# A fourth part, low by low, in the stacks of Q and K of a fused attention and feed-forward kernel

### What does this kernel compute?

```python
def attention(query, key, value):                 # (32, 128, 1024) each
    Q = query @ Wq + bq                           # 8 kv heads x 4 groups x 32
    K = key @ Wk + bk                             # 8 heads x 32
    V = value @ Wv + bv
    scores = einsum('bhgqd,bhkd->bhgqk', Q, K) / sqrt(32)
    y = einsum('bhgqk,bhkd->bhgqd', softmax(scores), V)
    return y.reshape(B, S, 1024) @ Wo + bo

x = x + tanh(g_xattn) * attention(layernorm(x), ctx, ctx)
x = x + tanh(g_ffn) * (layernorm(x) @ weight.T + bias + adapters(layernorm(x)))
```

### What does the change do?

Both stacks get a fourth part of 32 rows, so that the matmul also adds the product of the two low parts, and runs over all 128 partitions. The loops over the terms issue one load more for each stack and batch, and the wait counts 8 loads instead of 6.

```diff
-Q_STACK_TERMS = (0, 0, 1)
-K_STACK_TERMS = (0, 1, 0)
-S_ROWS = 3 * DH
+Q_STACK_TERMS = (0, 0, 1, 1)
+K_STACK_TERMS = (0, 1, 0, 1)
...
         if s == 0:
-            need(pe, g.qk_loaded[par], b.uses(2) * 6 * DMA + 6 * DMA)
+            need(pe, g.qk_loaded[par], b.uses(2) * 8 * DMA + 8 * DMA)
         need(pe, g.exp_done, b.n * UNITS + s - 1)
         for j in range(GROUPS):
             mm = nc.tensor.matmul(m.score_ps[s % 2][:, j * P:(j + 1) * P],
-                                  m.q_stack[par][0:S_ROWS, j, s, :],
-                                  m.k_stack[par][0:S_ROWS, r, half, :], start=True, stop=True)
+                                  m.q_stack[par][:, j, s, :],
+                                  m.k_stack[par][:, r, half, :], start=True, stop=True)
```

### Where does the old version spend its time?

The page is one execution under the profiler, slowest core; times in us unless marked ns, Lnnn a source line. Parts: engine busy times, 40 slices in busy tenths (PEclk is TensorE's granted clock), DMA queues, the critical chain, the costliest instruction groups (busy, mean ns, idle before and its releaser), DMA issues.

```text
span 1706.5 us, 33876 instructions
## 1 busy us (share of the span) xinstructions
PE 1670.8 (98%) x11140; PEld 1433.5 (84%) x11140; DVE 946.0 (55%) x1901; ACT 710.9 (42%) x2627; POOL 503.3 (29%) x408
## 2 busy tenths in 40 slices
PE   6899999999999999999999999999999999999999
PEld 5899999999999877777777777777668888888887
DVE  7554444444443466666666666666654444444442
ACT  4122222222222677777777777777621111111110
POOL 4231113111311455555555555555420000000000
PEclk9999999999999999999999999999999999999999
DMA  7755665566556865655555555556532222222221
GB/s 262 235 184 161 205 199 172 160 188 214 164 172 167 266 153 155 156 161 161 149 147 147 147 147 150 156 155 155 157 123 75 74 74 74 74 74 74 74 78 45
DMA packets 155492, 251.08 MB, mean 147 GB/s; under 512 B 18145, under 2 KB 106081, under 8 KB 155458
## 3 DMA queue, kind: packets, MB, share of 16 engines
q1 hardware_dynamic: 155458, 250.63, 50.2%
HBM read 170.86 MB, written 79.72 MB: 147 GB/s over the span
## 4 chain that ended last, share of the span: by engine, by line
PE 94%; DVE 3%; DMA 2%; ACT 1%; issue 0%; SPq 0%; POOL 0%; ACTq 0%; DVEq 0%
PE bank L585 30%; PE bank L644 21%; PE bank L707 21%; PE bank L609 7%; PE bank L598 6%; PE bank L625 4%; PE bank L691 2%; PE bank L678 2%; PE bank L714 1%; PE bank L713 1%; DMA queries<-q_ring_lo 1%; DVE wide_lo L893 0%; ACT probs L812 0%; DMA raw_x<-in_x_t 0%; DMA cT_raw<-in_ctx 0%
## 5 line engine op out<-in xcount | busy, mean ns | idle before, releaser
L812 ACT ACTIVATE probs<-bank,neg_max 128x128 f32<-128x128 f32 x1024 | 362.8, 367 | 190.5 <-DVE neg_max L1041 190.3
L1277 POOL TENSOR_TENSOR probs<-probs,inv_sum 128x512 f32<-128x512 f32 x256 | 266.5, 1041 | 354.6 <-DVE inv_sum L1047 354.6
L585 PE MATMUL bank<-xT_hi,wide_hi 128*128 128x256 f32 x1024 | 293.0, 286 | 7.9 <-DVE q_ring_lo L933 4.3
L585 PE MATMUL bank<-xT_hi,wide_lo 128*128 128x256 f32 x1024 | 291.5, 285 | 0.0
L585 PE MATMUL bank<-xT_lo,wide_hi 128*128 128x256 f32 x1024 | 291.4, 285 | 0.0
L1038 DVE TENSOR_REDUCE row_max<-bank 128x4 f32<-128x512 f32 x256 | 175.7, 686 | 94.4 <-PE bank L598 94.4
L812 ACT ACTIVATION_READ_ACCUMULATOR probs<-bank,neg_max 128x1 f32 x1024 | 208.0, 203 | 0.0
L585 PEld LDWEIGHTS bank<-xT_hi,wide_hi 128*128 128x128 f32 x1024 | 198.3, 194 | 8.7 <-DVE q_ring_lo L933 4.5
L789 ACT ACTIVATE q_ring_hi<-bank,bq_col 128x256 fp32r<-128x256 f32 x128 | 60.6, 475 | 331.9 <-PE bank L585 323.2
L585 PEld LDWEIGHTS bank<-xT_hi,wide_lo 128*128 128x128 f32 x1024 | 198.4, 194 | 0.0
L585 PEld LDWEIGHTS bank<-xT_lo,wide_hi 128*128 128x128 f32 x1024 | 198.3, 194 | 0.0
(11 more groups left out here) (129 smaller groups left out, 3607.7 us busy)
## 6 DMA issues: line engine op xcount, KB each, us to landing
q_stack<-queries SPq DMA_DIRECT2D x96, 512.0 KB, 6.9
cT_raw<-in_ctx SPq DMA_DIRECT2D x32, 512.0 KB, 6.4
x_nat<-in_x SPq DMA_DIRECT2D x32, 512.0 KB, 6.6
raw_x<-in_x_t SPq DMA_DIRECT2D x32, 512.0 KB, 6.9
queries<-q_ring_hi SPq DMA_DIRECT2D x64, 256.0 KB, 2.6
queries<-q_ring_lo SPq DMA_DIRECT2D x64, 256.0 KB, 2.7
raw_x<-in_x SPq DMA_DIRECT2D x32, 512.0 KB, 8.6
attended<-x_out SPq DMA_DIRECT2D x32, 512.0 KB, 8.0
```

What stands on the lines that cost most here:

```text
L585: mm = nc.tensor.matmul(out, weights, data, start=(r == 0), stop=(r == GROUP_MM - 1))
L812: ins = nc.scalar.activation(m.probs[s % 4][:, j, :], m.score_ps[s % 2][:, j * P:(j + 1) * P], ACT.Exp, bias=m.neg_max[:, s, j:j + 1], sca ...
L1277: nc.gpsimd.tensor_tensor(m.probs[s % 4][:, :, :], m.probs[s % 4][:, :, :], m.inv_sum[:, s, :].unsqueeze(2).broadcast_to([P, GROUPS, P]), ...
```

### How long did it take before?

| | before |
|---|---|
| measured, median of 3 | 1706.33 us |
| profiled execution, its time / its span | 1708.32 us / 1706.5 us |
| TensorE matmul busy | 1670.8 us (98%) |
| TensorE weight load busy | 1433.5 us (84%) |
| VectorE / ScalarE / GpSimd busy | 946.0 / 710.9 / 503.3 us |
| DMA: moved, share of the 16 engines | 251.08 MB, 50.2% (queue q1) |
| score matmuls (L598), 1024 | 144.1 us busy, 263 ns each |
| chain that ended last | PE 94%, DVE 3%, DMA 2%; of it the DMA of queries<-q_ring_lo 1% |
| loads of q_stack | 96 of 512 KB, 6.9 us from issue to landing |

### What did the forecast say?

The prediction took TensorE to bound the kernel in the attention stage. It summed 1706 + 54 + 3 to about 1763 us, put the likeliest time at 1760 us for possible absorption, and gave a range of 1728 to 1785 us.

### What happened to the run time?

Change in run time: +2.7%.

After the change the kernel takes 1752.11 us (median of 4 runs, 1749.19 to 1755.47), against 1706.49 us (median of 4 runs, 1704.44 to 1707.49). The ratio is 1.027, with a 95% interval of 1.0249 to 1.029: 45.6 us slower. The profiled execution after has a time of 1749.19 us and a span of 1747.4 us. It is 40.9 us over the span before (1706.5 us), 4.7 us less than the difference of the medians. Executions of one kernel differ by some us, and the longer ones mostly show the lower mean granted clock: the profiled one after had 0.994 and the other three 0.992 or 0.993, the profiled one before had 0.993 and took 1708.32 us, which is above its median.

What follows compares the result with a forecast made beforehand.

Steps and rivals of the forecast that it cites:

- the rows cost nothing: Score matmuls in the attention stage: 128 rows instead of 96 take nothing off TensorE and put nothing on it.
- x lands about 3.0 us later: Load of x, queued behind 640 KB more of Q and K per batch at about 210 GB/s: 3.0 us later.
- x had 1.1 us to spare: Attention stage: x lands at 1016.9 and GpSimd adds the bias at 1017.96, which leaves 1.1 us.
- GpSimd would start the addition 1.9 us late: Bias addition to x on GpSimd: with x landing at 1019.9 it starts 1.9 us late, ahead of the next division.
- the term of 1.8 us a batch, 54 us in all: TensorE in attention: nearly all of the 1.9 us becomes a hole, 1.8 us in each of 30 batches, 54 us.
- a wait of 0.84 us for the division: TensorE's transposes already wait 0.84 us in the weight-load row for GpSimd's division, taken as support for the hole.
- The 3 us at the turn to attention: Turn from projections to attention: a store of Q behind the first stack loads, with 640 KB ahead, adds 3 us.
- 3 us off for absorption: Whole kernel: following units may absorb part of the lateness, so the likeliest time is 1760 instead of about 1763 us.

### Why was the prediction right, and which term was too large?

**The main cause of the 45.6 us is that the added loads make x land too late for GpSimd.** The bias addition to x waits for it and holds up the division of the probabilities behind it, and TensorE's transposes wait for that division, 1.35 us in each of 29 batches, 39.1 us together. The prediction had this path and said 1760 us; measured were 1752.1 us, against 1706.5 us before. With the fourth loads kept but the scores back at 96 rows the kernel took 1750.5 us; with 128 rows but the fourth part loaded for two batches alone it took 1711.9 us; with the whole change and the bias addition moved two units down in GpSimd's order it took 1708.8 us, while the same move in the kernel before took 1705.5 us.

**That the rows cost nothing held.** The prediction took nothing off TensorE and put nothing on it. The change only has the score matmuls read 128 rows instead of 96. Weight loads of the scores take 190 ns with 128 rows and took 192 ns with 96; the score matmuls are busy 142.9 us and were busy 144.1 us. With 128 rows and the old loads an iteration took 20.58 us, against 20.57 us before.

**That x lands about 3.0 us later held.** The sum was 640 KB at 210 GB/s behind which x queues. The landing went from 8.7 to 11.5 us after the issue in the steady batches (those in the middle of the attention stage), 2.8 us, and the issue itself is 0.3 us later; the fourth load of K alone, 128 KB, made the landing 0.6 us later and that of Q alone, 512 KB, 2.4 us. The transfers of the one issuing engine land here in the order of issue: before the change a store issued at 1007.44 landed at 1015.6, the load of x issued at 1008.00 at 1016.9, and the values issued at 1012.12 at 1017.1. The Trainium skill, in "DMA: Bandwidth & Descriptors", section "Queues, rings and completion order", says that each DMA engine takes the descriptors of a ring in order while completion is not strictly in order. These landings agree with the first half, and none of them shows the second.

**That x had 1.1 us to spare, and that GpSimd would start the addition 1.9 us late, held.** On average x had 1.0 us to spare, and GpSimd waits 2.08 us for it. The fourth load of K alone, 0.6 us, stayed within the slack and cost nothing (1705.8 us against 1705.6), and the fourth load of Q alone, 2.4 us, cost 25.8 us (1731.4 us).

**The step that was mis-sized is the term of 1.8 us a batch, 54 us in all.** The prediction said that nearly all of the lateness becomes a hole on TensorE, because the weight-load row already had a wait of 0.84 us for the division. It measured 1.35 us a batch, 39.1 us over 29 batches; the thirtieth has no stack loads ahead of its x. Before the change the division ended at 1021.57 and the transposes started at 1022.17, 0.60 us later, since the eight matmuls with the values began at 1021.17 and TensorE was in them until then. After it the transposes start 0.05 us behind the division. That is a slack of 0.55 us between GpSimd and TensorE. Another 0.18 us lay ahead of the division, for which GpSimd stood idle before the change and doesn't after it. Together they are a second slack of 0.73 us behind the one of x, and 2.08 us of waiting for x leave 1.35 us of hole; with the fourth load of Q alone 1.43 us left 0.70 us. The 0.84 us were no sign of a tight division: with the bias addition moved two units down the weight loads show the same 0.84 us, with another releaser beside them.

**The 3 us at the turn to attention were near.** For the turn from the projections to the attention stage the prediction took 3 us, for a store of Q that has the added stack loads ahead of it. The store frees a ring slot, and TensorE gets a hole of 3.7 us ahead of the first values matmuls and one of 0.6 us before the first scores. With the steady waits gone, by the later bias addition, the whole change still costs 3.3 us beside its control (1708.8 against 1705.5 us); with two batches' fourth loads alone it was 6.2 us by the medians, more than the 4.4 us of new holes in its trace. The difference was not pursued.

The steady 39.1 us and the 4.3 us at the turn make 43.4 us. The two profiled executions, 40.9 us apart, differ by no more than that; of the 45.6 us between the medians 2.2 us are not in these holes and stay open. The prediction had 54 in place of 39, and took 3 us off for absorption by a guess. The absorption was there, but it was the 0.73 us in every batch, 21 us over 29 of them.

### What carries over to other kernels?

Before a transfer is added, look not at its own reader, which here had a whole batch of time, but at what queues behind it on the same engine, and at how much that has to spare: with 0.6 us more to its landing x cost nothing, with 2.8 us more it cost 1.35 us in 29 batches. If the late reader is on an engine that executes in order and isn't the bottleneck, what stands behind it there is what counts; moving that one instruction down by two units won back 43 of 45.6 us. And a wait in the weight-load row doesn't say that the slack is used up: ask when the matmul ahead of it ends.

### What did the runs show of the hardware?

SyncE's own issues took longer with more loads ahead of them. At the turn a store of q_ring_lo took SyncE 0.63 us to issue before the change, and 3.61 us after it. The timeline of SyncE after, start us and length us:

```profile
568.74 0.93 SPq L444 DMA_DIRECT2D values<-values_d  x1
569.71 1.86 SPq L353 DMA_DIRECT2D queries<-q_ring_hi  x1
571.62 3.61 SPq L353 DMA_DIRECT2D queries<-q_ring_lo  x1
```

The same three issues before the change:

```profile
566.69 0.49 SPq L445 DMA_DIRECT2D values<-values_d  x1
567.47 0.55 SPq L354 DMA_DIRECT2D queries<-q_ring_hi  x1
568.06 0.63 SPq L354 DMA_DIRECT2D queries<-q_ring_lo  x1
```

In both kernels the DMA engines were busy throughout at that point (a share of 1.02 from 566 to 569 us before, 1.06 after), so their being busy is not what differs. Two loads more stand ahead, and it would fit that a queue filled further holds up the issuing engine as well. That was not tested, and neither was where a bound lies.

The holes of 1.35 us in each batch did not take TensorE's clock down: from 1000 to 1100 us after the change the granted clock is 1.00. Behind the one hole of 3.7 us at the turn, which ended at 587.03, it was 0.64 on average from 586 to 590 us:

```profile
586.00:590.00 4.00, 2.97 (x13) 1.34 (x14) 2.47 (x5) 4.00 (x17) 0.98 (x1) 0.64 1.05 399
```

From 588 to 590 us it was 0.50, the lower level of 1.2 GHz, and from 592 us on 1.00 again. The eight values matmuls behind the hole took 1.92 us together, where the same eight take 1.07 us in a steady batch. The kernel before had such a stretch too, 0.83 on average from 590 to 600 us behind its hole of 2.3 us.

VectorE's negation of the maxima (L1041), which takes 0.17 us, took 1.47 us in one batch of the kernel before, from 1018.90 to 1020.37, while GpSimd's bias addition ran until 1020.34; after the change the same instruction ended at 1007.75, when the addition ended at 1007.73. With the addition two units later no such instruction in 640 to 1220 us took more than 0.20 us. What held it was not tested; with x in time it costs nothing, since the kernel before gained nothing from the later addition (1705.5 against 1705.7 us).
